# Cross-attentions of a decoder: softmax sums of the odd key blocks on GpSimd, and another order of the rough scores

**Profile.** The page is one execution under the profiler, slowest core; times in us unless marked ns, Lnnn a source line. Parts: engine busy times, 40 slices in busy tenths (PEclk is TensorE's granted clock), DMA queues, the critical chain, the costliest instruction groups (busy, mean ns, idle before and its releaser), DMA issues. The chain is left out here.

```text
span 1473.4 us, 19977 instructions; the slowest of 8 cores (1461.9 to 1473.4 us)
## 1 busy us (share of the span) xinstructions
PE 1194.8 (81%) x7503; PEld 490.2 (33%) x7504; DVE 1103.9 (75%) x1435; ACT 823.7 (56%) x1425; POOL 540.2 (37%) x318
## 2 busy tenths in 40 slices
PE   5789788778595794699999999991699999992694
PEld 2322132132141261122222212210477777771132
DVE  5889999999989757767777777747756665653863
ACT  4587677677656343366656565660277655551262
POOL 1989989999999603000000000013300000003001
PEclk9778789799676685599999999995799999996696
DMA  6354354354463248000000000001020200006000
GB/s 166 72 128 116 86 129 121 95 129 111 102 154 102 74 104 176 1 1 1 1 1 1 1 1 1 1 1 20 11 55 23 75 5 8 9 5 166 1 2 7
DMA packets 51977, 83.40 MB, mean 57 GB/s; under 512 B 10552, under 2 KB 31690, under 8 KB 51882
## 3 DMA queue, kind: packets, MB, share of 16 engines
q1 hardware_dynamic: 49786, 82.13, 22.7%
q10 hardware_dynamic: 2096, 0.01, 0.1%
HBM read 60.19 MB, written 6.20 MB: 45 GB/s over the span
## 5 line engine op out<-in xcount | busy, mean ns | idle before, releaser
L1415 ACT ACTIVATE xa_att_probs<-psum 128x512 f32<-128x512 f32 (+1 forms) x468 | 256.4, 594 | 187.9 <-PE psum L1328 187.9
L787 DVE TENSOR_TENSOR_SCAN ssm_h<-psum,ssm_state,ssm_dbx 128x512 f32<-128x512 f32 x256 | 307.5, 1263 | 24.9 <-ACT psum L668 8.6
L555 POOL TENSOR_TENSOR ssm_dbx<-ssm_u,ssm_rows 128x1024 f32<-128x1024 f32 x128 | 299.6, 2366 | 16.3 <-DVE ssm_h L787 9.9
L1464 DVE TENSOR_REDUCE xa_att_tops<-psum 128x2 f32<-128x802 f32 (+1 forms) x240 | 224.4, 985 | 73.2 <-PE psum L1285 72.9
L905 PE MATMUL psum<-ssm_h,ssm_sum_states 128*64 128x512 f32 x512 | 181.1, 773 | 80.4 <-DVE ssm_h L796 67.1
L668 ACT ACTIVATE psum<-ssm_delta,ssm_a_neg 128x512 f32<-128x512 f32 x256 | 172.0, 686 | 85.9 <-DVE ssm_h L787 85.1
L1505 POOL TENSOR_TENSOR xnT<-xnT 128x512 f32<-128x512 f32 (+1 forms) x10 | 11.6, 1164 | 476.2 <-DVE xnT L1495 476.2
L1328 PE MATMUL psum<-xa_qs,xa_ks 128*128 128x512 f16 (+2 forms) x520 | 150.3, 372 | 4.7 <-DVE xa_qs L1470 4.4
L1350 PE MATMUL psum<-xa_att_probs,xa_att_ones 128*32 128x512 f32 (+3 forms) x1040 | 128.0, 564 | 4.2 <-ACT xnT L1397 4.2
L563 POOL TENSOR_TENSOR ssm_h<-ssm_h,ssm_rows 128x1024 f32<-128x1024 f32 (+1 forms) x64 | 121.0, 1891 | 4.0 <-ACT ssm_state L681 4.0
L1340 PE MATMUL psum<-xa_att_probs,xa_v 128*32 128x512 f32 (+1 forms) x832 | 111.6, 609 | 0.0
(11 more groups left out here) (277 smaller groups left out, 1823.6 us busy)
## 6 DMA issues: line engine op xcount, KB each, us to landing
ssm_rows<-ssm_bc_rows SPq DMA_DIRECT2D x128, 256.0 KB, 4.2
ssm_delta<-early SPq DMA_DIRECT2D x28, 256.0 KB, 4.1
ssm_u<-early SPq DMA_DIRECT2D x28, 256.0 KB, 6.0
xa_qs<-xa_q_scratch SPq DMA_DIRECT2D x12, 256.0 KB, 10.7
xa_ks<-xa_k_scratch SPq DMA_DIRECT2D x3, 800.5 KB
xa_ks<-context_keys_scratch SPq DMA_DIRECT2D x3, 800.5 KB, 11.4
X<-in_x SPq DMA_DIRECT2D x4, 512.0 KB, 10.3
early<-in_ctx_t SPq DMA_DIRECT2D x2, 800.5 KB, 7.9
```

Source lines behind the costliest of these rows:

```text
L555: pool.tensor_tensor(dbx[:, s % 2, i:i + 2, :], u[:, half, i:i + 2, :], rows[:, s % ROWS, 0:1, :].to_broadcast([P, 2, W]), ALU.mult).then_ ...
L787: dve.tensor_tensor_scan(h[:, s % HS, i, :], da_bank[(s * ND + i) % DA][:, :], dbx[:, s % 2, i, :], state[:, at:at + 1], ALU.mult, ALU.add ...
L1415: act.activation(probs[0:rows, at % PROBS, i * TOGETHER:(i + 1) * TOGETHER, :].rearrange("p h q -> p (h q)"), score_place(n)[0:rows, :], A ...
L1464: dve.tensor_reduce(tops[:, pair, qt, :, c], out[:, :, 0:width], AX_X, ALU.max).then_inc(freed, 1)
```

**Old kernel.**

| | before |
| --- | --- |
| time, median of 3 runs | 1466.68 us (1465.73 to 1468.9) |
| profiled execution: time of the slowest core, span | 1473.4 us, core 2 |
| spans of the 8 cores in it | 1461.9 to 1473.4 us |
| TensorE busy | 1194.8 us (81%) |
| VectorE busy | 1103.9 us (75%) |
| ScalarE busy | 823.7 us (56%) |
| GpSimd busy | 540.2 us (37%) |

**Task.**

```python
# layer 0, called with aud_fea = layernorm(x), img_fea = ctx_1024 (1601 rows)
query, key, value = (aud_fea, img_fea, img_fea)    # aq = 1
attn = jnp.einsum('bhnd,bhmd->bhnm', q, k) * scale
attn = jax.nn.softmax(attn, axis=-1)
x = jnp.einsum('bhnm,bhmd->bhnd', attn, v)
...
# layer 1: the sequence asks, the context has keys and values
attn = jnp.einsum('bhnd,bhsd->bhns', q, k) * scale
attn = jax.nn.softmax(attn, axis=-1)
out = jnp.einsum('bhns,bhsd->bhnd', attn, v)
out = out.transpose(0, 2, 1, 3).reshape(B, N, C)
return out @ proj_w.T + proj_b
```

**Modification.** GpSimd adds the probabilities of key blocks 1, 3, 5, 7, 9 and 11 of a unit into one sum for each head (`prob_sum`); in the last unit of the first cross-attention only those of blocks 1, 3 and 5. TensorE's ones matmuls run for the other blocks alone, and once more at the unit's end for the sum (`add_sums`). A slot of `probs` comes free when its block's ones matmuls, or its add and its values matmuls, are done. `normalise` of the unit before stands after the add of block 7. The list of the rough scores is another one: its places count thirds of a key block (after the first scores, after the last, at the end).

```diff
--- before
+++ after
@@ -1153,15 +1153,34 @@
         neg_top = sb("neg_top", [P, 2, QT, 2])
         top_parts = sb("top_parts", [P, 2, QT, 2, HD], F16)
         probs = sb("probs", [P, PROBS, HPC, GROUP])
+
+
+        SUMMED, SUMMED_LAST = (1, 3, 5, 7, 9, 11), (1, 3, 5)
+        sum_blocks = [SUMMED_LAST if b == NU - 1 and spare_pool is not None else SUMMED for b in range(NU)]
+        den_blocks = [[k for k in range(NK) if k not in blocks] for blocks in sum_blocks]
+        counted, added_by, summed_by, added_all, summed_all = Steps(), {}, {}, [], []
+        for b in range(NU):
+            for k in den_blocks[b]:
+                added_by[b, k] = counted.next()
+            added_all.append(counted.next())
+        counted = Steps()
+        for b in range(NU):
+            for k in sum_blocks[b][1:]:
+                for h in range(HPC):
+                    summed_by[b, k, h] = counted.next()
+            for h in range(HPC):
+                summed_by[b, sum_blocks[b][0], h] = summed_by[b, sum_blocks[b][1], h]
+            summed_all.append(counted.value)
         ones = sb("ones", [P, HD])
 
         place = g.xnT[:, :, :].rearrange("p k t -> p (k t)")
+        prob_sum = place[:, 0:HPC * GROUP].rearrange("p (h q) -> p h q", q=GROUP)
         o_norm = place[:, HPC * GROUP:(HPC + HALVES) * GROUP].rearrange("p (h q) -> p h q", q=GROUP)
         den, rden = (place[:, (HPC + HALVES + i) * GROUP:(HPC + HALVES + i + 1) * GROUP] for i in range(2))
         keys_cleared, copied, taken = sem("keys_cleared"), sem("copied"), sem("taken")
         cleared, filled, freed, top_step, top_ready = (
             sem("cleared"), sem("filled"), sem("freed"), sem("top_step"), sem("top_ready"))
-        scored, exped, weighed, added = sem("scored"), sem("exped"), sem("weighed"), sem("added")
+        scored, exped, weighed, added, summed = sem("scored"), sem("exped"), sem("weighed"), sem("added"), sem("summed")
         o_kept, den_kept, rden_ready, o_ready, x_biased = (
             sem("o_kept"), sem("den_kept"), sem("rden_ready"), sem("o_ready"), sem("x_biased"))
 
@@ -1179,7 +1198,7 @@
 
         slots = {(v, k): {"values": [], "scores": [], "end": []} for v in range(NU + 2) for k in range(NK)}
         PLACES = ("values", "scores", "end")
-        FOURS_AT, ROWS_AT = (-2, 0, 2, 4, 6, 8, 9, 11, 13, 15, 19, 21, 25, 27, 29, 30), 35
+        FOURS_AT, ROWS_AT = (-2, 0, 2, 4, 6, 8, 10, 12, 14, 16, 19, 22, 24, 26, 28, 30), 35
 
         def add_items(v, place, items):
             at = divmod(v * NK * len(PLACES) + place, len(PLACES))
@@ -1348,7 +1367,13 @@
                     pe.wait_ge(den_kept, b)
                 for h in range(HPC):
                     mm = pe.matmul(den_bank[h * HD:(h + 1) * HD, 0:GROUP], ones[0:rows, :], probs[0:rows, slot, h, :],
-                                   start=(k == 0), stop=(k == NK - 1))
+                                   start=(k == 0), stop=False)
+                mm.then_inc(added, 1)
+
+            def add_sums(b):
+                pe.wait_ge(summed, summed_all[b])
+                for h in range(HPC):
+                    mm = pe.matmul(den_bank[h * HD:(h + 1) * HD, 0:GROUP], ones[:, :], prob_sum[:, h, :], start=False, stop=True)
                 mm.then_inc(added, 1)
 
             pe.wait_ge(cleared, 2)
@@ -1375,8 +1400,10 @@
                     weigh(*before)
                 for n, item in items[upto_values:upto_scores]:
                     fill(v, item, n)
-                if weighing:
+                if before in added_by:
                     add_up(*before)
+                if weighing and before[1] == NK - 1:
+                    add_sums(before[0])
                 for n, item in items[upto_scores:]:
                     fill(v, item, n)
 
@@ -1390,7 +1417,7 @@
                 act.copy(o_norm[:, b % HALVES, :], o_bank[:, 0:GROUP]).then_inc(o_kept, 1)
 
             def keep_den(b):
-                act.wait_ge(added, (b + 1) * NK)
+                act.wait_ge(added, added_all[b])
 
                 if b >= 1:
                     act.wait_ge(rden_ready, b * len(END["rden"]))
@@ -1410,8 +1437,14 @@
                     for i in range(SCORES):
                         n = at * SCORES + i
                         act.wait_ge(scored, n + 1)
-                        if i == 0 and at >= PROBS:
-                            act.wait_ge(added, at - PROBS + 1)
+                        if at >= PROBS:
+                            user = divmod(at - PROBS, NK)
+                            if user not in added_by:
+                                act.wait_ge(summed, summed_by[*user, (i + 1) * TOGETHER - 1])
+                            if i == 0 and user in added_by:
+                                act.wait_ge(added, added_by[user])
+                            elif i == 0:
+                                act.wait_ge(weighed, at - PROBS + 1)
                         act.activation(probs[0:rows, at % PROBS, i * TOGETHER:(i + 1) * TOGETHER, :].rearrange("p h q -> p (h q)"),
                                        score_place(n)[0:rows, :], ACT.Exp).then_inc(exped, 1)
                     if k == LAG - 1 and b >= 1:
@@ -1513,9 +1546,23 @@
             if proj_t is not None:
                 pool.tensor_tensor(x[:, :, :], x[:, :, :], proj_b[:, :].rearrange("p (o c) -> p o c", o=1)
                                    .to_broadcast([P, x.shape[1], C]), ALU.add).then_inc(x_biased, 1)
+            def add(b, k):
+                first, last = sum_blocks[b][0], sum_blocks[b][1]
+                pool.wait_ge(exped, (b * NK + k + 1) * SCORES)
+                if k == last and b >= 1:
+                    pool.wait_ge(added, added_all[b - 1])
+                for h in range(HPC):
+                    if k != last:
+                        pool.wait_ge(summed, summed_by[b, k - 2, h])
+                    before = probs[:, (b * NK + first) % PROBS, h, :] if k == last else prob_sum[:, h, :]
+                    pool.tensor_tensor(prob_sum[:, h, :], before, probs[:, (b * NK + k) % PROBS, h, :], ALU.add).then_inc(summed, 1)
+
+            NORMALISE_AFTER = 7
             for b in range(NU):
-                if b >= 1:
-                    normalise(b - 1)
+                for k in sum_blocks[b][1:]:
+                    add(b, k)
+                    if b >= 1 and k == min(NORMALISE_AFTER, sum_blocks[b][-1]):
+                        normalise(b - 1)
                 if spare_pool is not None and b == NU - 1:
                     spare_pool(pool)
             normalise(NU - 1)
```

**Outcome.** Run time went up by 1.2%.

| | before | after |
| --- | --- | --- |
| time, median | 1467.79 us (4 runs) | 1485.63 us (4 runs, 1480.75 to 1487.69) |
| ratio to the kernel before, 95% interval | 1 | 1.012 [1.0098, 1.0143] |
| profiled execution, slowest core's span | 1473.4 us | 1478.9 us |
| first cross-attention: first exponential to last copy of a denominator | 608.8 to 992.1 us: 383.3 | 596.6 to 991.4 us: 394.8 |
| second cross-attention, the same | 1380.7 to 1437.2 us: 56.5 | 1382.5 to 1442.6 us: 60.2 |

The kernel became about 18 us slower; about 23 us less was forecast. In the profiled executions the two stages that the diff touches account for 11.5 + 3.7 = 15 us.

What follows compares the result with a forecast made beforehand. TensorE was taken to set the pace. A gain of 3.0 us a unit, 21 us in seven units, plus 1.5 us in the last gave 1466.7 - 22.5 = 1444 us, range 1434 to 1456.

Steps and rivals of the forecast that it cites:

- TensorE sets the pace, and a ones group is 1.0 us of its path: First cross-attention: TensorE is busy 40.9 of 42.0 us; one group of ones matmuls takes 1.0 us of the path.
- 3.0 us a unit is left: First cross-attention: of 5.0 us saved a unit, 1.5 go to exponential waits and 0.5 to VectorE, leaving 3.0 us.
- the wait for exponentials: Relieved blocks, first cross-attention: the next block's second score waits some 0.25 us; six blocks cost 1.5 us a unit.
- The group of four rough-score matmuls: Relieved block: TensorE brings about 0.67 us of rough scores while ScalarE does both exponentials in 1.51 us.
- Waits for VectorE's reductions: First cross-attention: VectorE needs 28.5 us over nine blocks lasting about 30 us on TensorE; 0.5 us a unit charged.
- the eighth unit: Last unit of the first cross-attention: loses a net two ones groups; 1.5 us is left as gain.
- GpSimd keeps up: First cross-attention: adds of 1.27 us a head make 5.1 us a summed block, against 6.7 us for two key blocks.
- The way to the other side: GpSimd's adds run at 2 us beside VectorE, holding back ScalarE and TensorE: 1478 us; chance of slower 0.06.
- The clock was taken as staying at full: First cross-attention: TensorE's 40.9 of 42.0 us busy was read at full clock; no term for a lower clock.
- Second cross-attention: I count 0: Adds of 0.72 us, 2.9 a block against 2.4: GpSimd may eat the last unit's gain, up to 5 us; 0 counted.

**Why the prediction was wrong.**

The forecast was 1444 us, a gain of 22.5, with 1434 to 1456 as its range; measured was a loss of about 18 us. The main cause: GpSimd's adds of key blocks 9 and 11 run while VectorE splits the next unit's row maxima into two parts, each such short operation there waits for the end of an add, VectorE's next work is late by as much, and TensorE waits for it. (A unit is one group of queries and one half of the heads; the first cross-attention has eight.) With only those adds cut to one column in the first cross-attention, the kernel went from 1.012 to 0.9968 times the time before, which is 1.5% or some 22 us, and that stage from 391.4 to 373.6 us.

- **"TensorE sets the pace, and a ones group is 1.0 us of its path": right for the kernel before.** It spends 48.3 us a unit on every core, and TensorE is idle for 1.1 us of them.
- **"3.0 us a unit is left" once the ones groups are gone: mis-sized, 1.5 us.** The forecast charged 0.25 us a relieved block for the wait for exponentials; it was 0.53. The group of four rough-score matmuls, which was to fill that wait, was taken at 0.67 us; the timeline of before already had it at 0.28 us (785.58 to the ones group at 785.86). So a relieved block gave back 0.47 us of its 1.0, not 0.75. Waits for VectorE's reductions grew by 1.0 us a unit, where 0.5 was charged. With all adds cut to one column, most units took 46.8 us, the first cross-attention 374.9 us instead of 383.4, and the kernel was 0.73% faster (ratio 0.9927), half of the 1.5% forecast; on cores 0 to 3 alone it was 0.95% (in that group of runs the other four cores were slow with the kernel before too). Of the eighth unit 1.5 us was forecast; it went from 38.0 to 35.65 us.
- **"GpSimd keeps up": right as a rate in the first cross-attention, and the wrong question.** Its adds took 1.27 us beside VectorE, as forecast, and ScalarE waited for one only once, for 0.6 us. The way to the other side was looked for in slower adds. What became slower was VectorE: `tensor_scalar` on 8 elements a partition from 0.18 to 0.85 us (the first of two in a unit) and `scalar_tensor_tensor` from 0.19 to 1.2 us, each ending with an add. These operations total under 1 us a unit before, and the forecast has no term for them; but they stand in a chain that TensorE waits for, and it waited 1.64 us more a unit. Units without a spell at half clock (see the next point) went from 46.8 to 48.5 us by the adds, about 1.7 us in each of some six or seven units: 10 to 12 us. The Trainium skill, page "SBUF — State Buffer", section "Who interferes with whom", says that VectorE and GpSimd share a port pair under an exclusive lock, that a VectorE operation with two SBUF inputs contends with a GpSimd one that reads SBUF, that one in a 2-port mode, which `tensor_scalar` can enter, contends too, and that an operation with at most one SBUF input outside those modes doesn't. The trace agrees: the reduction among the short operations stays at 0.19 us and the addition with one input in PSUM at 0.68 us, while `scalar_tensor_tensor`, with two SBUF inputs, and `tensor_scalar` are held. That `tensor_scalar` ran in a 2-port mode no run here shows.
- **The clock was taken as staying at full: wrong.** After the idle stretch towards a unit's end (TensorE busy 2.13 us of the 4 from 788 us, then 2.90 of the 4 from 796 us) the granted clock fell to 0.5 for about 7 us (a spell at half clock); such units took 50.3 to 51.8 us, 2 to 3 us more, in three or four of six units on each core, and the last of the six was longer on seven cores. Those six units sum to 297.0 to 301.7 us on the eight cores, against 288.7 us without such a stretch (five of 48.5 and one of 46.1): 8 to 13 us. With zero-weight matmuls in that idle stretch there were 16 spells at half clock on the eight cores instead of 35, the six units took 291.0 to 297.3 us and the ratio was 1.0088. With the adds of blocks 9 and 11 cut there were 12. What exactly starts one stays open.
- **"Second cross-attention: I count 0": wrong by 3 to 4 us.** GpSimd did set the pace there, but the add was taken at 0.72 us. Beside VectorE's weight preparation it took 1.31 us, the last unit's sum was 8.4 us late, and the stage went from 56.5 to 60.2 us. With ones matmuls for all its blocks and no adds there, it took 55.5 us and the kernel's ratio was 1.0073. With all adds cut to one column it took 50.2 us, so there was something to win there too.

Together, by the first cross-attention's medians over the cores: 22.5 us of gain was forecast, the kernel with all adds cut to one column gained 8.5 (14 short, the spells that it still has included), and whole adds then cost 16.5 us, of which 10 to 12 are the held operations and most of the rest the clock. With 3 us in the second cross-attention and 2 between the two that makes 36 of the 40 us between forecast and measurement. The new list of rough scores isn't the main cause: with the old one units still took 48.0 to 48.3 us, or above 50 with a spell. Its first cross-attention was 3.5 us shorter than the changed kernel's and its second 2.7 us longer; what the list costs in all was not separated.

The range failed because the collision wasn't in it: every term was a rate, averaged over a unit, while the loss came from which instructions stand beside each other at its end.

**What to carry to other kernels.**

Before moving work to GpSimd, list the short VectorE operations in a chain that another engine waits for, and ask of each whether it reads two SBUF tensors or runs in a 2-port mode; each can then cost up to one whole GpSimd instruction, however small it is (0.19 us became 1.2 here). Put the GpSimd work where VectorE reads PSUM, and keep it away from the ends of stages: here the adds of three blocks a unit were free and those of two cost some 18 to 22 us. And when TensorE is relieved, follow one step with the work removed to see what it waits for next, and where it then idles, as its clock fell behind such idle stretches here.

**What the runs showed of the hardware beyond that.**

- The holding goes both ways. A GpSimd add of 128x256 elements took 0.72 us where nothing held it and 1.31 us on average (0.7 or 1.7 us each) beside VectorE operations on two SBUF tensors, which themselves went from 1.22 to 1.63 us. Beside reductions from PSUM an add of 128x512 took 1.27 us, as long as the multiplications of that size in the kernel before.
- Such slowed operations can cost time behind the stage. With TensorE's work as before and the adds beside it, both cross-attentions took as long as before, but VectorE's weight preparation ended 6.2 us after the second one's last copy, and on cores 0 to 3 the kernel took 6.2 us more.
- Whether an 8-element operation took 0.2 or 1.2 us depended on where it fell between the adds: with TensorE's work as before and the same adds, one of a unit's four was held, for 1.1 us, and TensorE never waited.
- The granted clock fell to half within a stretch in which TensorE was partly idle (0.84 in the 4 us from 736 us, 2.40 of them busy) or some 8 us behind it (from 800 us), and not at each such stretch: of units with the same work, some had a spell and some hadn't.
